# Folding eight of twelve heads in the last mixing tile, and moving image 1's tail scaling to ScalarE

### Which function is being tuned?

```python
h = tok(x)                                # 16 image tokens, layer norm of 3840 features, projected to 192
h = concat([h, txt], axis=1)              # 144 tokens of 192 per image
h = h + L0_attn(layernorm(h))             # causal attention, 12 heads of 16
h = h + L0_ffn(layernorm(h))              # a second attention; q, k, v get a routed low-rank addition (8 experts, top 2)
h = h + L1_attn(layernorm(h))             # per token: attention across the 12 heads, not across tokens
h = h + L1_ffn(layernorm(h))              # 8 experts, top 2, and a shared one, 192 -> 384 -> 192

def L1_attn(x):                           # the mixing: every token on its own
    q1, q2, k1, k2, v = split(x @ W_attn.T)            # v: [token, 12 heads, 16]
    a1, a2 = softmax(q1 @ k1.T * s), softmax(q2 @ k2.T * s)   # [token, 12, 12]
    return ((a1 - lam * a2) @ v * c).reshape(B, N, 192) @ W_out.T
```

### What does the change do?

In the last mixing tile VectorE multiplies heads 0 to 7, folds heads 4 to 7 onto 0 to 3, and then multiplies heads 8 to 11; TensorE adds four folded terms and four single ones (eight instead of six). Six fillers are put around these steps. Of image 1's tail, VectorE only forms the inverse, earlier in its list; ScalarE scales `pb` into a new buffer, and VectorE builds `lb` from the unscaled `pb` with the inverse as a scalar in the same instruction. In the second attention the first half of image 0's values is projected ahead of the wait for the second chunk of q. The weights of the mixing layer are loaded as 96 rows instead of 97.

```diff
+FOLDED = 4
+        pb_scaled = sb("pb_scaled", [R, C, T])
+        pb_own = pb[:, 1, :, 128:T]
         def halved_values(add, i, c):
-            return add(p[:, 0:H // 2], p[:, 0:H // 2], p[:, H // 2:H], ALU.add)
+            return add(p[:, 0:FOLDED], p[:, 0:FOLDED], p[:, FOLDED:2 * FOLDED], ALU.add)
-        def head_values(multiply, i, c):
+        def head_values(multiply, i, c, heads=slice(0, H)):
...
# loads
-                    if t.shape[0] == R + 1 and l < 2:
+                    if t.shape[0] == R + 1:
                         sp.dma_start(t[0:R], a[n][0:R]).then_inc(ld_l[l], 16)
# ScalarE
+            def scaled_tail(l):
+                act.wait_ge(inv_b_ready, l + 1)
+                for c in range(C):
+                    ins = fn(pb_scaled[:, c], pb[:, 1, c, :], ACT.Identity, scale=inv_b[:, 1, c:c + 1])
+                ins.then_inc(pb_ready[1], 1)
                 transposed(l, 1, 1)
+                scaled_tail(l)
                 transposed(l, 1, 2)
# VectorE
+            def tail_inverse(l):
+                dve.wait_ge(expb_done[1], l + 1)
+                rec(inv_b[:, 1], total_b[:, 1]).then_inc(inv_b_ready, 1)
+            def tail_left(l):
+                dve.wait_ge(inv_b_ready, l + 1)
+                for c in range(C):
+                    ins = stt(lb[:, 1, c], pb_own[:, c].unsqueeze(2).to_broadcast([R, TB, HC]), inv_b[:, 1, c:c + 1],
+                              head_q[:, :].unsqueeze(1).to_broadcast([R, TB, HC]), ALU.mult, ALU.mult)
+                ins.then_inc(lb_ready[1], 1)
-                normalise_tail(l, 0)
+                normalise_tail(l)
                 transposed_a(l, 0, 2)
+                tail_inverse(l)
                 transposed_b(l, 0)
                 factors(l, 0)
-                normalise_tail(l, 1)
+                tail_left(l)
                 factors(l, 1)
...
             for c in range(C):
-                mix_values(2, c)
+                mix_values(2, c, slice(0, 2 * FOLDED))
                 dve.wait_ge(av_dve, 2 * C + c + 1)
                 halved_values(tt, 2, c).then_inc(halves_done, 1)
+                head_values(tt, 2, c, slice(2 * FOLDED, H)).then_inc(last_heads, 1)
# TensorE
                 if l == 1:
+                    values_in(l, 0, slice(0, 1))
                     pe.wait_ge(q1_ready, 1)
...
-                values_in(l, 0)
+                values_in(l, 0, slice(l, 2))
...
+            def sum_folded(c):
+                for n, heads in enumerate((range(0, FOLDED), range(2 * FOLDED, H))):
+                    if n == 0:
+                        pe.wait_ge(halves_done, 2 + c)
+                    else:
+                        pe.wait_ge(last_heads, c + 1)
+                    for b in heads:
+                        ins = mm(ps[0:R, 4 + c, 0:TR], prod[2][:, b * D + c * R:b * D + (c + 1) * R],
+                                 ident[0:TR, 0:TR], start=b == 0, stop=b == H - 1)
+                ins.then_inc(av_sum, 1)
             mix_project(1, 1)
-            pe.wait_ge(halves_done, 2)
-            sum_values(2, 0, H // 2)
+            keep_clock(1, 1)
+            sum_folded(0)
+            keep_clock(1, 1)
             mix_project(2, 0)
-            pe.wait_ge(halves_done, 3)
-            sum_values(2, 1, H // 2)
+            keep_clock(2, 1)
+            sum_folded(1)
+            keep_clock(1, 1)
             mix_project(2, 1)
+            keep_clock(1, 1)
             mean_of_product(3)
```

More of the change, by code:

```diff
@@ L241, in program @@
             sems(n, G) for n in ("pb_ready", "inv_ready", "lb_ready", "pv_done", "o_ready"))
+        inv_b_ready = sem("inv_b_ready")
         proj_done, mean_part, mean_added = sem("proj_done"), sem("mean_part"), sem("mean_added")
@@ L249, in program @@
         tie_ready = sem("tie_ready")
-        mix_v = sem("mix_v")
+        mix_v, last_heads = sem("mix_v"), sem("last_heads")
         mix_proj, mix_qk, mix_copied, prod_dve, score_sum = (
@@ L316, in halved_values @@
             p = prod[i].rearrange("p (b n) -> p b n", b=H)[:, :, c * R:(c + 1) * R]
-            return add(p[:, 0:H // 2], p[:, 0:H // 2], p[:, H // 2:H], ALU.add)
-        def head_values(multiply, i, c):
[L321 to L324, removed]
+            return add(p[:, 0:FOLDED], p[:, 0:FOLDED], p[:, FOLDED:2 * FOLDED], ALU.add)
+        def head_values(multiply, i, c, heads=slice(0, H)):
+            vh = qkvt[:, i, 2, :].rearrange("p (b d) -> p b d", b=H)[:, heads]
+            ph = mix[:, i, 0].rearrange("p a b -> p b a")[:, heads, c * HC:(c + 1) * HC]
+            dst = prod[i].rearrange("p (b a d) -> p b a d", b=H, a=H)[:, heads, c * HC:(c + 1) * HC]
+            shape = [TR, heads.stop - heads.start, HC, HD]
             return multiply(dst, ph.unsqueeze(3).to_broadcast(shape), vh.unsqueeze(2).to_broadcast(shape), ALU.mult)
@@ L819, in factors, with normalise_tail @@
                 cp(inv_x[:, b], inv[:, b].unsqueeze(2).to_broadcast([128, H, HD])).then_inc(inv_ready[b], 1)
-            def normalise_tail(l, b):
-                dve.wait_ge(expb_done[b], l + 1)
-                step(rec(inv_b[:, b], total_b[:, b]))
+            def normalise_tail(l):
+                dve.wait_ge(expb_done[0], l + 1)
+                step(rec(inv_b[:, 0], total_b[:, 0]))
                 for c in range(C):
-                    ins = ts(pb[:, b, c, :], pb[:, b, c, :], inv_b[:, b, c:c + 1], None, ALU.mult)
+                    ins = ts(pb[:, 0, c, :], pb[:, 0, c, :], inv_b[:, 0, c:c + 1], None, ALU.mult)
                 step(ins)
-                dve.sem_inc(pb_ready[b], 1)
+                dve.sem_inc(pb_ready[0], 1)
                 for c in range(C):
-                    ins = tt(lb[:, b, c], pb[:, b, c, 128:T].unsqueeze(2).to_broadcast([R, TB, HC]),
+                    ins = tt(lb[:, 0, c], pb[:, 0, c, 128:T].unsqueeze(2).to_broadcast([R, TB, HC]),
                              head_q[:, :].unsqueeze(1).to_broadcast([R, TB, HC]), ALU.mult)
-                ins.then_inc(lb_ready[b], 1)
+                ins.then_inc(lb_ready[0], 1)
+            def tail_inverse(l):
[7 more added lines that the diff above has]
+                ins.then_inc(lb_ready[1], 1)
             def transposed_b(l, b):
@@ L930, in mix_softmax_out, with mix_values @@
                 step(tt(mix[:, i, 0], mix[:, i, 0], mix[:, i, 1], ALU.add))
-            def mix_values(i, c):
+            def mix_values(i, c, heads=slice(0, H)):
                 dve.wait_ge(mix_copied, i + 1)
-                head_values(tt, i, c).then_inc(av_dve, 1)
+                head_values(tt, i, c, heads).then_inc(av_dve, 1)
             for i in range(2):
@@ L1227, in transposes_b @@
                 for c in range(C):
-                    tr(dst[:, c * R:(c + 1) * R], pb[:, b, c, 0:128], ident[0:R, 0:R])
+                    tr(dst[:, c * R:(c + 1) * R], (pb_scaled[:, c, 0:128] if b else pb[:, b, c, 0:128]),
+                       ident[0:R, 0:R])
                 for c in range(C if l == 1 else 0):
```

### What did one profiled run look like?

The page is one execution under the profiler, slowest core; times in us unless marked ns, Lnnn a source line. Parts: engine busy times, 40 slices in busy tenths (PEclk is TensorE's granted clock), DMA queues, the critical chain, the costliest instruction groups (busy, mean ns, idle before and its releaser), DMA issues.

```text
span 199.7 us, 3747 instructions; the slowest of 8 cores (195.0 to 199.7 us)
## 1 busy us (share of the span) xinstructions
PE 185.7 (93%) x1387; PEld 149.6 (75%) x1387; DVE 138.6 (69%) x351; ACT 79.8 (40%) x264; POOL 47.9 (24%) x100
## 2 busy tenths in 40 slices
PE   7894999999979999899999999999999999999992
PEld 2461476686956565667859899867999999999991
DVE  0685357779357557784579999836759987998572
ACT  2040134697114143973531011024437654673430
POOL 6000007998192498920000000000030000000001
PEclk9999699999999999999999999999699999999999
DMA  5999992271600064251000000000000344000001
GB/s 142 259 303 265 292 268 87 67 209 43 233 7 0 0 213 143 81 170 52 2 0 3 0 0 3 0 0 3 0 0 0 92 155 191 3 0 0 3 2 44
DMA packets 7578, 16.66 MB, mean 83 GB/s; under 512 B 1509, under 2 KB 2725, under 8 KB 7560
## 3 DMA queue, kind: packets, MB, share of 16 engines
q1 hardware_dynamic: 7000, 16.08, 26.6%
q10 hardware_dynamic: 560, 0.34, 0.7%
HBM read 16.19 MB, written 0.22 MB: 82 GB/s over the span
## 4 chain that ended last, share of the span: by engine, by line
PE 68%; DVE 16%; DMA 7%; SPq 2%; ACT 2%; issue 2%; POOLq 0%; DVEq 0%
DMA work<-in_wtok 7%; PE ps L1446 4%; PE ps L1449 4%; PE ps L1450 4%; PE ps L1448 4%; PE ps L1447 4%; PE ps L1370 3%; PE ps L1355 3%; PE ps L1197 3%; PE ps L1181 3%; PE ps L1260 2%; PE ps L1088 2%; PE ps L1345 2%; DVE work L325 2%; PE ps L1362 2%; PE ps L1163 2%
## 5 line engine op out<-in xcount | busy, mean ns | idle before, releaser
L1034 PE MATMUL ps<-filler 128*128 128x512 bf16 x73 | 22.8, 429 | 2.4 <-POOL ones_d L371 1.3
L595 ACT ACTIVATE work<-ps 128x288 f32<-128x288 f32 x27 | 11.1, 412 | 25.6 <-PE ps L1450 25.5
L495 ACT ACTIVATE work<-ps,nmax 128x128 f32<-128x128 f32 (+1 forms) x48 | 18.4, 529 | 6.8 <-DVE nmax L801 6.8
L977 DVE TENSOR_TENSOR work<-work,ps 128x288 f32<-128x288 f32 x24 | 10.8, 452 | 8.9 <-ACT work L595 7.4
L1446 PE MATMUL ps<-y_hi,wa_hi 128*128 128x288 f32 x54 | 16.9, 312 | 0.0
L1449 PE MATMUL ps<-y_hi,wb 128*128 128x288 f32 x54 | 16.3, 303 | 0.0
L1448 PE MATMUL ps<-y_hi,wa_lo 128*128 128x288 f32 x54 | 16.3, 302 | 0.0
L1447 PE MATMUL ps<-y_lo,wa_hi 128*128 128x288 f32 x54 | 16.3, 302 | 0.0
L1450 PE MATMUL ps<-y_lo,wb 128*128 128x288 f32 x54 | 16.3, 302 | 0.0
L424 POOL TENSOR_TENSOR work<-work,mean 128x288 f32<-128x288 f32 (+1 forms) x2 | 1.6, 834 | 61.0 <-DVE work L979 61.0
L1034 PEld LDWEIGHTS ps<-filler 128*128 128x128 bf16 x73 | 7.5, 111 | 10.5 <-issue 5.6
(11 more groups left out here) (281 smaller groups left out, 481.4 us busy)
## 6 DMA issues: line engine op xcount, KB each, us to landing
raw_a<-in_wgu_a SPq DMA_DIRECT2D x9, 384.0 KB, 3.7
raw_b<-in_wgu_b SPq DMA_DIRECT2D x9, 384.0 KB, 4.2
work<-in_wtok SPq DMA_DIRECT2D x5, 576.0 KB, 10.2
raw_d<-in_wdn SPq DMA_DIRECT2D x9, 288.0 KB, 6.0
w_qkv<-in_w_qkv SPq DMA_DIRECT2D x2, 432.0 KB
work<-in_tok_x SPq DMA_DIRECT2D x1, 480.0 KB, 3.5
w_qkv<-in_w_qkv SPq DMA_DIRECT2D x1, 436.5 KB
w_out<-in_w_out SPq DMA_DIRECT2D x2, 144.0 KB, 14.2
```

Of the source, the lines that this page charges most:

```text
L495: ins = fn(pa[:, b, hh // HC, 0:KEYS[l], hh % HC], src, ACT.Exp, bias=nmax[:, b, hh:hh + 1], accum_out=total[:, b, hh:hh + 1])
L1034: mm(ps[:, bk, :], full(filler), filler[:, :].unsqueeze(1).to_broadcast([128, 4, 128]), start=True, stop=True)
```

### How long did it take before?

| | us |
|---|---|
| median of three timed runs | 200.75 |
| lowest of the three | 199.84 |
| profiled execution: its own time | 201.5 |
| profiled execution: span of its slowest core (core 4) | 199.7 |
| span of the other seven cores | 195.0 to 198.1 |
| busy on core 4: PE, DVE, ACT, POOL | 185.7, 138.6, 79.8, 47.9 |
| share of the chain that ended last: PE, DVE, DMA | 68%, 16%, 7% |

### Faster or slower?

New time over old: 0.9928, so faster.

The kernel became a little faster: 199.44 us against 200.94 (medians of 20 runs each), ratio 0.9928 with a 95% interval of 0.9903 to 0.9953. The forecast was 201.2, in a range of 199.4 to 202.6, as a slight loss. Ratios, and the counts of core spans further down, are of the faster runs alone, without those in which some cores ran longer at a lower clock.

What follows compares the result with a forecast made beforehand. The prediction took TensorE to bound the last mixing tile, slightly later than VectorE; 1.5 (tile) - 0.6 (values) + 0.2 (early inverse), about 1 us, on a time before between 199.84 and 200.75, gave 201.2 us, range 199.4 to 202.6.

Steps and rivals of the forecast that it cites:

- four fillers ahead of ready work: Last mixing tile: of six fillers at 0.24 us, two fall into waits and cost nothing; four cost 0.9 us.
- The way to the other side: Expert layer, core 4: fillers and fuller TensorE keep the clock up, recovering 1.75 us; kernel ends not slower, 199.6 us.

### Why was the prediction wrong?

**The main cause is the load of 96 rows instead of 97, which the prediction set at nothing** because the mixing layer needs those weights long after they land. Alone on the kernel before, it took the time to 0.9891 of it (0.9849 to 0.9934); with the 97 rows put back the changed kernel took 201.66 us, 1.0066 of before, instead of 199.44. The failed step was to ask when the load is needed and not what is queued behind it. With 97 rows the next issue in the queue took 11.92 us instead of 0.43 on core 4, and the third expert's last weights, further back in the queue, landed 13.16 us after their issue, at 54.2 us, instead of 5.94 us after it, at 44.5. The last 97 DMA packets of 4,608 bytes on core 4 before, the size of one row of these weights, start one after another, mostly 0.17 us apart, from 31.3 to 49.9 us; after the change the last packet of this size starts at 33.7. From 46 to 49.5 us they are all that moves but for a single packet of 4 bytes, and the window there (columns: length, busy us of PE, PEld, DVE, ACT, POOL, granted clock, DMA share, GB/s) shows a DMA share of 0.06, about one engine of sixteen:

```profile
46.00:49.50 3.50, 3.47 (x43) 2.49 (x43) 3.28 (x11) 2.12 (x8) 3.35 (x7) 1.00 0.06 26
```

The Trainium skill's page "DMA: Bandwidth & Descriptors", section "Why a DMA increments its semaphore by 16 and not by 1", states that a transfer is split over the largest number of engines, up to 16, that divides the slowest dimension of both its sides; 97 is prime, so that would be one engine, and 96 gives 16. The trace agrees (share 0.06).

**Late weights cost time through two engines that the load never touches.** GpSimd splits the third expert's weights when they land, and before the change that was during the layer norm behind the first attention, where VectorE's instructions on 96x3 numbers took 0.33 to 0.53 us beside GpSimd on core 4 and 0.16 without it. That made the stretch from the first attention's projection to the gate's matmuls, 6.77 us undisturbed, up to 7.91 us long. Both halves of this were shown: with the weights delayed by a wait and no 97-row load, the stretch was 7.52 to 8.02 us on all cores; with the 97-row load but GpSimd held back until the second attention, it was 6.77 on all, although the weights landed as late as before. (The held-back work then slowed the second attention by 1.8 us, so that the time of this run, 201.92 us, shows no gain.) The instruction of the same chain that reads one operand from PSUM kept its 0.15 us beside GpSimd. The Trainium skill's page "SBUF — State Buffer", section "Who interferes with whom", says that a VectorE instruction with two SBUF inputs contends with a GpSimd instruction that reads SBUF; the trace agrees (0.53 us against 0.15).

**The second cost is TensorE's clock.** Behind a layer norm stretched in this way (7.40 to 7.70 us), at 58 to 66 us, TensorE's granted clock fell to half (1.2 instead of 2.4 GHz) on three of eight cores with the 97 rows in the changed kernel and on three with the artificial delay; on none of the 24 cores in the profiles of the changed kernel, of the load alone and of the changed kernel with the old tile. One such fall made the stretch from the gate to the low-rank projection 7.89 us instead of 6.21. The profiled execution of before happened to show none there, so the trace gives the load 0.7 us a core (13.69 to 12.98 us from projection to low-rank projection, mean of eight), while the timed runs gave 2.2 (200.9 x 0.0109). A core with a mean clock under 0.986, which is about two falls in its span, is found in 29 of 168 timed core spans of before and in 21 of 72 with the 97 rows put back into the changed kernel, but in 6 of 264 in the four kernels with 96 rows and no delay (in none of 56 with the load alone). The metric is the slowest of eight cores, so a fall on any one of them can lengthen the time. That these falls make up the rest of the 2.2 us is likely but not shown: the timed runs do not say where in the span a fall lies.

**The mixing tile was right.** A loss of 1.5 us was forecast from eight terms for six and four fillers ahead of ready work; the tile's stretch, from VectorE's first product to the mean, grew from 6.36 to 7.83 us, and undoing the tile brought 6.36 back. Terms and fillers were not undone apart; the sums over heads took 1.52 us instead of 1.23 for each half, which leaves 0.9 us for the fillers, as forecast.

**The values moved ahead of the wait were right, and slightly undersized.** Half of image 0's values, projected while TensorE waited for the second chunk of q, were to gain 0.6 us. The stretch that holds them became 0.75 us shorter, and stayed so with the tail undone.

**The tail on ScalarE came out the other way.** The scaling of image 1's tail, moved to ScalarE, was to return next to nothing because TensorE was taken to be full behind it, and the earlier inverse was to lose 0.2 us. The move of the scaling gains 0.45 us in the first attention and 0.37 in the second, measured by putting the scaling back on VectorE. TensorE was not full: on core 4 before the change, the weight load of the matmuls on `lb` waited in both attentions for VectorE's multiplication that builds `lb`:

```profile
49.59 0.41 PEld L1236 LDWEIGHTS ps<-const,work 96*96 96x96 f32 x4 [0.56 <-DVE work L830]
...
90.05 0.41 PEld L1236 LDWEIGHTS ps<-const,work 96*96 96x96 f32 x4 [0.28 <-DVE work L830]
90.06 0.51 PE L1236 MATMUL ps<-const,work 96*96 96x16 f32 x4
```

After the change neither waits, and with the scaling put back the first waits 0.57 us again. In the second attention, on core 4, the values start at 88.31 us before, and the matmuls on `lb` 1.75 us later. After the change the values start at 83.48 and these matmuls 1.56 us later, with ScalarE's scaling and VectorE's one pass ahead of them:

```profile
82.66 0.76 ACT L518 ACTIVATE pb_scaled<-pb,inv_b 96x144 f32<-96x144 f32 x2
...
83.69 0.54 DVE L854 SCALAR_TENSOR_TENSOR work<-pb,inv_b,const 96x96 f32<-96x96 f32 x2
...
85.04 0.43 PE L1263 MATMUL ps<-const,work 96*96 96x16 f32 x4
```

The early inverse cost nothing that the runs show: the stretch ahead of these values is 20.1 us with it and without it.

**The way to the other side named a time near the result, 199.6, by a mechanism that did not act.** The fillers were to hold the clock at the start of the expert layer. That fall showed on 2, 5 and 6 of eight cores in three kernels with the fillers and on 3 or 4 of eight in the five without. It was also priced too high: 1.75 us were counted, but a core with it needed 61.8 us instead of 60.8 from the first expert matmul to the end. So that the time came near 199.6 is luck.

So the sum, forecast as 1.5 (tile) - 0.6 (values) + 0.2 (tail and inverse) with nothing for the load, measures 1.47 - 0.75 - 0.8, about zero, and the load is the gain: 199.42 us with it alone, 199.44 with the whole change.

### What carries over to other kernels?

For each load that a change touches, ask what is issued behind it in the same queue, and look at the issue times: here one of 11.92 us, where 96 rows gave 0.43, pointed at the transfer ahead of it, which held the queue. Where a row can be left out of a load (97 to 96 here), leave it out or load it apart, and follow a late transfer to the engine that works on it and to what that engine then runs beside. When the cores differ in a stretch that does the same work on each (6.77 to 7.91 us), look for something whose arrival varies; here it was the landing of weights, and the slowest core sets the time.

### What was not expected of the hardware?

- A single odd row cost about 2.2 us of the time (ratio 0.9891 without it), although the weights it belongs to were needed only at 100.5 us on core 4: by way of a queue, of VectorE slowed beside GpSimd and, as far as the profiles show, of the clock.
- VectorE's instructions with both operands in SBUF took up to 0.53 instead of 0.16 us on three numbers per row beside GpSimd, and a 96x96 multiplication 0.58 instead of 0.25 (medians); the normalisation of 96x288 with one operand in PSUM took 0.45 us with GpSimd at work or idle.
- Six us of GpSimd work moved beside the second attention's tail cost 1.8 us there, more than beside the layer norm (up to 1.1 us, without the fall of the clock).
